# Three moves in the order of work of one stretch: when products are added to x, where further norms and memsets stand, and where two bias copies stand

## The edit

On VectorE, the product of layer c of batch i-3, not i-2, is added to x in slot i, between the statistics and the scaling; the last of them in this function (batch 6) stands behind the loop. The copies of two biases (`dve_low_weights(e, 2)`) move ahead of the scaling of slot 2. On GpSimd, the further norms (b of batch 7, m of batch 0) and the two memsets move from the end of slots 3, 5, 2 and 4 to the next slot, behind its dequantising and ahead of its norm; the memsets wait for that dequantising.

```diff
@@ dve_layers
                 if i < B:
                     dve_mixed(e, "b", i)
                     norm_begin_dve(e, "c", i)
+                if i == 2:
+                    dve_low_weights(e, 2)
+                if i >= 3:
+                    dve_c_result(e, i - 3)
                 if i >= 1:
                     norm_scale(e, "c", i - 1, NT // 2, NT)
...
                 elif i == 1:
                     dve_low_weights(e, 0)
                     dve_low_weights(e, 1)
-                elif i == 2:
-                    dve_low_weights(e, 2)
                 elif i == 3:
                     norm_begin_dve(e, "b", B - 1)
                 elif i == 5:
                     norm_begin_dve(e, "m", 0)
-                if i >= 2:
-                    dve_c_result(e, i - 2)
+            dve_c_result(e, B - 2)
@@ pool_layers
                     pool_dequantise(e, "w", c_q8[:, 1, 0:NQ, :], scale_w[:, :], wd, NQ)
+                if i == 3:
+                    e.wait_ge(*dequant.at(("c", i - 2)))
+                    e.memset(key_h1[KR:KR + 1, :, :].bitcast(F32), 1.0).then_inc(*set_low.up("key row"))
+                    e.wait_ge(*set_low.at("key row"))
+                elif i == 4:
+                    norm_pool(e, "b", B - 1, True)
+                elif i == 5:
+                    e.wait_ge(*dequant.at(("c", i - 2)))
+                    e.memset(cq[QR:QR + 2, :, :].bitcast(F32), 1.0).then_inc(*set_low.up("query rows"))
+                    e.wait_ge(*set_low.at("query rows"))
+                    e.memset(ones_col[:, :], 1.0).then_inc(*set_low.up("ones"))
+                elif i == 6:
+                    norm_pool(e, "m", 0, True)
                 if i < B:
                     norm_pool(e, "c", i, True)
...
                 if i >= 1:
                     pool_c_scale(e, i - 1)
-                if i == 3:
-                    norm_pool(e, "b", B - 1, True)
-                elif i == 5:
-                    norm_pool(e, "m", 0, True)
-                elif i == 2:
-                    e.wait_ge(*scaled.at(("c", i - 1)))
-                    e.memset(key_h1[KR:KR + 1, :, :].bitcast(F32), 1.0).then_inc(*set_low.up("key row"))
-                    e.wait_ge(*set_low.at("key row"))
-                elif i == 4:
-                    e.wait_ge(*scaled.at(("c", i - 1)))
-                    e.memset(cq[QR:QR + 2, :, :].bitcast(F32), 1.0).then_inc(*set_low.up("query rows"))
-                    e.wait_ge(*set_low.at("query rows"))
-                    e.memset(ones_col[:, :], 1.0).then_inc(*set_low.up("ones"))
```

## The computation

```python
x = x + 0.5 * ffn0(layernorm(x))     # a: two of eight low-rank experts, chosen by batch
x = x + attn0(layernorm(x))          # w: attention within windows of 64
x = x + 0.5 * ffn0(layernorm(x))     # b: as a
x = x + 0.5 * ffn1(layernorm(x))     # c: the rows are quantised in blocks of 32 to FP6,
                                     #    dequantised, times a quantised weight, plus bias
x = x + attn1(layernorm(x))          # m: latent attention, 8 heads, 1024 keys
x = x + 0.5 * ffn1(layernorm(x))     # d: as c
```

## Where the time went without the edit

| what | before |
|---|---|
| median of 3 runs | 1821.54 us (1814.57 to 1821.82) |
| the profiled execution's own time | 1816.68 us |
| its span in the profile | 1814.9 us |
| mean granted TensorE clock | 0.967 of full speed |
| PE, PEld, DVE, ACT, POOL busy | 92%, 67%, 77%, 63%, 65% of the span |

### Profiler output for the unedited kernel

One profiled execution on the slowest core, in us unless ns is written; L12 is line 12 of the kernel. 1 busy time (PEld: TensorE's weight loads), 2 busy tenths in 40 slices (PEclk: granted clock), 3 DMA queues, 4 the chain that ended last, 5 costly groups with the idle time before them and its releaser, 6 DMA issues.

```text
span 1814.9 us, 39662 instructions
## 1 busy us (share of the span) xinstructions
PE 1664.2 (92%) x15057; PEld 1217.1 (67%) x15057; DVE 1388.4 (77%) x2976; ACT 1138.4 (63%) x2222; POOL 1178.1 (65%) x909
## 2 busy tenths in 40 slices
PE   4679899999877899999999999999999999999995
PEld 3557777777665567676766766766676677677674
DVE  5557677776577888878888888888887888888862
ACT  5447677777676456666656566666656756665662
POOL 4300100110165398898898988989889898898892
PEclk9889999999977899999999999999999999999997
DMA  4556666664000000000001001001001000100101
GB/s 123 139 138 156 161 148 165 153 156 106 29 1 1 1 8 9 11 7 9 8 9 20 7 11 19 11 7 19 10 9 21 7 10 7 21 8 10 19 10 30
DMA packets 198676, 81.47 MB, mean 45 GB/s; under 512 B 152552, under 2 KB 177492, under 8 KB 198356
## 3 DMA queue, kind: packets, MB, share of 16 engines
q1 hardware_dynamic: 198484, 78.93, 19.5%
HBM read 39.79 MB, written 29.88 MB: 38 GB/s over the span
## 4 chain that ended last, share of the span: by engine, by line
PE 53%; DVE 11%; POOL 2%; issue 1%; ACT 1%; DMA 0%; SPq 0%; POOLq 0%; ACTq 0%
PE pair L1824 12%; PE pair L1877 11%; PE pair L1881 11%; PE pair L1935 10%; DVE amax L1832 4%; PE pair L1928 4%; PE pair L1649 2%; DVE o_inv L1945 1%; PE pair L1640 1%; POOL w_mix L1906 1%; DVE stats L485 1%; PE pair L1663 1%; DVE q_low L1753 1%; DVE key_hl L1767 1%; DVE cq L1764 1%
## 5 line engine op out<-in xcount | busy, mean ns | idle before, releaser
L1892 ACT ACTIVATE prob<-pair 128x512 f32<-128x512 f32 x1024 | 604.7, 598 | 420.4 <-PE pair L1881 342.2
L1832 DVE TENSOR_REDUCE amax<-pair 128x1 f32<-128x512 f32 x1024 | 670.4, 682 | 133.9 <-PE pair L1824 131.8
L1824 PE MATMUL pair<-key_hl,q_hi 128*128 128x512 f32 x1024 | 437.4, 429 | 11.4 <-DVE amax L1832 8.1
L1877 PE MATMUL pair<-q_hi,key_hl 128*128 128x512 f32 x1024 | 404.5, 395 | 2.6 <-ACT prob L1892 2.6
L1881 PE MATMUL pair<-q_low,key_h 65*128 65x512 f32 x1024 | 405.3, 396 | 0.0
L1906 POOL TENSOR_TENSOR w_mix<-w_mix,prob 128x1024 f32<-128x1024 f32 x160 | 382.3, 2389 | 24.8 <-ACT prob L1892 8.2
L1906 POOL TENSOR_TENSOR Wm<-Wm,prob 128x1024 f32<-128x1024 f32 x155 | 369.8, 2386 | 20.8 <-ACT prob L1892 4.1
L520 POOL TENSOR_SCALAR veps<-mv 128x8 f32<-128x8 f32 x47 | 11.4, 243 | 460.5 <-DVE mv L493 459.7
L1824 PEld LDWEIGHTS pair<-key_hl,q_hi 128*128 128x128 f32 x1024 | 195.4, 191 | 117.2 <-issue 51.1
L1935 PE MATMUL pair<-prob,values 128*32 128x256 f32 x4096 | 246.0, 380 | 0.0
L1186 DVE TENSOR_REDUCE mx_neg<-pair 128x4 f32<-128x512 f32 x256 | 164.8, 686 | 94.5 <-PE pair L1090 93.8
(11 more groups left out here) (209 smaller groups left out, 2222.3 us busy)
## 6 DMA issues: line engine op xcount, KB each, us to landing
rows_mem<-once SPq DMA_DIRECT2D x128, 128.0 KB, 2.0
queries<-rows_mem SPq DMA_DIRECT2D x64, 256.0 KB, 4.6
keys<-rows_mem SPq DMA_DIRECT2D x16, 1024.0 KB, 7.3
rows_mem<-once SPq DMA_DIRECT2D x128, 64.0 KB, 1.9
q_low<-shift_cols SPq DMA_DIRECT2D x512, 0.5 KB, 2.0
yT<-o_norm SPq DMA_DIRECT2D x256, 32.0 KB, 1.9
x<-x_dram SPq DMA_DIRECT2D x8, 512.0 KB, 7.3
out_dram<-x SPq DMA_DIRECT2D x7, 512.0 KB, 3.4
```

The source lines that it names most:

```text
L1824: e.matmul(row_bank(("row", r, i)), q_hi[:, k, t * P:(t + 1) * P], key_hl[:, b % 2, i * HALF:(i + 1) * HALF], start=True, stop=True, skip_ ...
L1832: e.tensor_reduce(amax1[:, u % 2, t, i:i + 1], row_bank(("row", r, i)), AX_X, ALU.max).then_inc(*row_maxed.up((r, i)))
L1877: e.matmul(bank(j), key_hl[:, b % 2, ks], q_hi[:, k, sl], start=True, stop=False, skip_group_check=True)
L1892: e.activation(prob1[:, g % P_BUFS, half * HALF:(half + 1) * HALF], bank(K_BANKS[(2 * g + half) % 3]), ACT.Exp, scale=SCALE1).then_inc(*ke ...
```

## Timing with the edit

The kernel needs nearly the same time, 0.39% less.

| what | before | after |
|---|---|---|
| median | 1820.04 us (1814.57 to 1822.4, 8 runs) | 1811.77 us (1808.84 to 1814.3, 8 runs) |
| ratio to before, 95% interval | | 0.9961 (0.9945 to 0.9977) |
| the profiled execution's own time | 1816.68 us | 1814.3 us |
| its span in the profile | 1814.9 us | 1812.5 us |

The medians are 8.3 us apart; by the ratio, which is used from here on, the kernel is 7.1 us faster (4.2 to 10.0 us). The waits view of the kernel after, 505 to 588 us (who waited for whom; us in total, times, longest), shows that VectorE's wait of the earlier trace rows has shrunk from 16.5 to 4.5 us, and that a wait of GpSimd (L1258, the dequantising) for ScalarE's rounding (L1254) has come up: 12.3 us, where the same view of before has 5.9 us.

A forecast was written before the change was run, and what follows sets the result against it. The prediction took VectorE, with its waits for layer c's products, to set the pace. Six slots would take 57 us, not 66.7 (9.7 less), about 1 us returning: 1821.5 - 8.5 = 1813 us, between 1806 and 1820.

The forecast's parts named there:

- VectorE sets the pace, through 16.5 us of waits for products: Where the change acts, VectorE sets the pace; its only wait to speak of is for layer c's products, 16.5 us.
- the 15.4 us that could go at most: Slots 2 to 7: VectorE's wait for layer c's products inside the 66.7 us; removing all would leave 51.3 us.
- The next limit is 8.3 us a slot, the ring of rounding, dequantising, turning, copying and norming: ScalarE, GpSimd and TensorE, from one batch's rounding to the next: 8.3 us without notable wait, holding back some gain.
- 9.5 us a slot, 57 us for six slots: Slots 2 to 7: estimated time after the change, in place of 66.7 us, so 9.7 us less.
- The further norms, placed behind a dequantising, delay the multiplication by the scales, and this is within the 9.5 us a slot: GpSimd: the moved norms let TensorE turn earlier but delay the same slot's scaling; covered by 9.5 us a slot.
- About 1 us comes back in slot 8: VectorE, slot 8: batch 5's addition, now ahead of the scaling, waits for its product; about 1 us returns.
- 9.7 - 1 = 8.7 us: Six slots 2 to 7 save 9.7 us, of which about 1 us returns in slot 8.
- What is won in the stretch reaches the end: Layer m begins on the stretch's last results and VectorE keeps it full, so about 8.5 us reaches the end.

## Afterwards

### Why the prediction was right in the sum, and what it missed

The prediction was 1813 us, 8.5 us below before. Measured were 1811.77 us and a ratio of 0.9961 (0.9945 to 0.9977), which is 7.1 us below before. The main cause of the outcome is the one it named: the products of layer c are added to x one slot later, so VectorE no longer waits for them in the middle of its own work. With this one move alone the stretch of layers b and c (from layer b's addition to batch 2 to the first q_low of layer m, the low part of its queries) took 68.0 us in place of 77.85 us, and the time was 0.9924 (0.9897 to 0.9951) of before. The full change had 72.1 us: with GpSimd left in its old order and VectorE's part alone (additions and bias copies) the stretch took 66.8 us, so GpSimd's new order gave back 5.3 us.

Point by point:

- **VectorE sets the pace, through 16.5 us of waits for products.** Right; 4.5 us of them are left in the changed kernel. Of the 15.4 us that could go at most, VectorE's part alone took 11.3 us out of the distances from one of GpSimd's multiplications by the scales to the next: three of the six fell, from 13.16, 12.13 and 11.44 us to 8.62, 8.70 and 8.07 us, and the other three stayed at 9.81, 9.81 and 11.10 us.
- **The next limit is 8.3 us a slot, the ring of rounding, dequantising, turning, copying and norming.** (A ring is a closed chain of steps that comes round once a slot.) Near in number: 8.07 to 8.70 us for the slots without a further norm, with VectorE's part alone. That this ring was the limit is not shown. In the slot of 8.07 us GpSimd had no gap but one of 1.39 us for the rounding, between its multiplication, its dequantising and its norm, and VectorE had its scales ready at 557.60 us, just when GpSimd ended that norm: chains that the forecast did not add up were as long. The slots with a further norm took 9.81 us there and in the kernel before alike.
- **9.5 us a slot, 57 us for six slots.** VectorE itself passed slots 2 to 7 in 55.8 us (512.09 to 567.87 us), 9.3 us a slot. With VectorE's part alone it took 52.0 us, 8.7 us a slot. The estimate was too high for what VectorE's part does, and it came out near because GpSimd's part cost 3.8 us of it.
- **The further norms, placed behind a dequantising, delay the multiplication by the scales, and this is within the 9.5 us a slot.** This is the step that failed, and for the memsets there was no term: the delay was not paid for within the 9.5 us, a part of it came back in slot 8. Both made a longer ring: GpSimd multiplies (1.91 us), waits 1.39 us for ScalarE's rounding, dequantises (1.91 us), then does a memset (1.8 us) or a further norm (some 2.6 us), then the norm of the slot (some 2.6 us), then multiplies again. It had no other gap, and the distances in the slots with a further norm were 10.62 and 10.55 us, where the kernel before had 9.81 us. Behind the multiplication, where they used to stand, the norms lie mostly in the time in which GpSimd waits for the rounding. From slot 2 to slot 7 its multiplications came 9.8 us apart on average, more than the 9.5 us. With VectorE's part alone the time was 0.9947 (0.9927 to 0.9967) of before. With GpSimd's part alone (further norms and memsets moved, VectorE in its old order) it was 0.9991 (0.9976 to 1.0005) of before and the stretch 1.4 us shorter: by the stretch the same order helps a little while VectorE waits, and costs once it doesn't.
- **About 1 us comes back in slot 8.** Too low. VectorE had run ahead of the longer ring, and the wait stood in slot 8: 3.33 and 0.82 us for the products of batch 5. With the additions themselves 5.4 us passed before the scaling of that slot (567.87 to 573.32 us). Up to this scaling the kernel before took 66.7 us and the changed one 61.2 us. That is 5.5 us less, where 9.7 - 1 = 8.7 us was forecast.
- **What is won in the stretch reaches the end.** Right: from the first q_low to the end it took 1227.5 us before and 1228.3 us after.

That the sum came out close is in part luck, since two errors met: VectorE's part alone won more than was forecast for the whole (11.0 us of the stretch, against 8.5), and GpSimd's part took 5.3 us of it. By the stretch, 5.75 us were won and not 8.5; the interval of the timed gain (4.2 to 10.0 us) holds both numbers.

The 5.3 us divide in the traces as follows. From the multiplication of slot 2 to that of slot 7 the changed kernel took 48.84 us and VectorE's part alone 45.01 us, 3.8 us more. This is the ring and not the clock of TensorE: in the changed kernel ScalarE stood 0.80 to 2.47 us for GpSimd ahead of every rounding in between, and GpSimd waited for nothing but that rounding. The other 1.5 us stand in the distance from slot 7 to slot 8 (12.56 against 11.10 us), where VectorE waits for the products of batch 5. From TensorE's first transpose for them to the addition it took 6.05 us in the changed kernel and 4.37 us with VectorE's part alone. TensorE had stood 3.48 us, and its granted clock was 0.62 from 565.1 to 569.6 us; with VectorE's part alone it had stood 1.59 us, and the clock was 1.00 from 554.8 to 557.7 us. The timeline of TensorE in the changed kernel, 505 to 585 us:

```profile
565.15 1.85 PE L1318 MATMUL pair<-cst,prob 128*128 128x128 f32 x8 [3.48 <-POOL prob L1258]
566.80 2.85 PE L1674 MATMUL pair<-yT,Wt 128*128 128x512 f32 x4
```

and with VectorE's part alone, 505 to 575 us:

```profile
554.88 1.09 PE L1318 MATMUL pair<-cst,prob 128*128 128x128 f32 x8 [1.59 <-POOL prob L1258]
555.80 1.88 PE L1674 MATMUL pair<-yT,Wt 128*128 128x512 f32 x4
```

Theories that fell: that the cost was GpSimd's operations holding VectorE's scalings, which took up to 4.03 us in place of 1.1. When the scaling was put ahead of the addition, that of one slot fell from 4.03 to 1.08 us and the slot stayed at 9.91 us, against 9.94 us, since GpSimd was later still. Other scalings grew in that run (4.07 and 2.69 us), so this is shown for the one slot. And that the memsets were the costly half: with them put back and the norms left, the stretch was 71.7 us, with the norms put back and the memsets left it was 70.7 us, with both put back 66.8 us. Each alone brings most of the cost, and in the two kernels with one of them put back a part of it is TensorE's lower clock (sixteen products in 3.17 to 3.62 us, against 1.95 us).

What stays open: the timings do not part the changed kernel from VectorE's part alone (the intervals of the ratios overlap); the 5.3 us rest on one profile of each, though the six distances account for all of them. No run held TensorE's clock fixed, so its share is read from the timelines and not tried.

### What to carry to other kernels

When a change takes the waits from the engine that sets the pace, add up the next ring with everything that the same change puts on it: what helped a waiting pipeline may bind the fast one. Further work on a helper engine belongs into the gap in which that engine waits for its partner, here between its multiplication and the partner's rounding, and not behind the wait. And measure a local change between two marks around it in the profile: here the untouched part ahead of the first mark moved by 7 us from one execution to another.

### What the runs showed of the hardware

VectorE's scaling from SBUF to SBUF (128x128 fp32, four in a row) takes 0.34 us for one. Beside a wide operation of GpSimd it does not run slower, it stands until that ends. In the kernel before, the timeline of 560 to 592 us has:

```profile
575.81 1.91 POOL L1258 TENSOR_TENSOR prob<-c_q,c_scale 128x1024 f32<-128x1024 fp8e4 x1 [1.38 <-ACT c_q L1254]
```

with a group of four scalings from 576.25 us beside it, which took 2.32 us; the chain of waits has its last three from 577.80 us on, 0.08 us after GpSimd's end at 577.72 us. After the change, the dequantising from 542.70 us and the memset behind it (544.67 to 546.47 us) held the same group twice, 4.03 us in all; single ones of the four took up to 1.94 us. The additions that read PSUM kept their time beside the dequantising (1.25 us for two from 541.66 us), and so did a reduction, 1.22 us, where it fell beside a dequantising and a memset (with the scaling put ahead of the addition, from 537.69 us). The Trainium skill, "SBUF — State Buffer", section "Who interferes with whom", says that VectorE in a two-port mode and GpSimd take a shared pair of ports for a whole instruction and the other one stands; the wide operations agree. It does not hold here for the small ones: beside the 128x8 power of GpSimd (534.39 to 536.13 us) the four scalings from 535.23 us took 1.11 us.

TensorE's clock did not follow from the idle time alone. With VectorE's part alone it stood 2.73 us before 528.00 us and 2.75 us before 546.51 us (timeline of TensorE, 505 to 575 us):

```profile
528.00 1.97 PE L1318 MATMUL pair<-cst,prob 128*128 128x128 f32 x8 [2.73 <-POOL prob L1258]
...
546.51 1.09 PE L1318 MATMUL pair<-cst,prob 128*128 128x128 f32 x8 [2.75 <-POOL prob L1258]
```

The first eight transposes took 1.97 us, the second 1.09 us; the mean granted clock was 0.62 from 528 to 532 us and 1.00 from 546.5 to 550 us. So what a wait of this length costs has to be read in the profile each time.
